# A state-space convolution over 128 channels: the old channel's state decay on VectorE alone, in place in PSUM, and a new order of work on four engines

### What is the reference?

```python
def _get_kernel(log_dt, C, log_A_real, A_imag, length):       # H=128 channels, N=64 states
    Cc = C[..., 0] + 1j * C[..., 1]
    dt = jnp.exp(log_dt)
    A = -jnp.exp(log_A_real) + 1j * A_imag
    dtA = A * dt[:, None]
    P = dtA[:, :, None] * jnp.arange(length, dtype=jnp.float32)
    Cs = Cc * (jnp.exp(dtA) - 1.0) / A
    return 2.0 * jnp.einsum('hn,hnl->hl', Cs, jnp.exp(P)).real

def cond(u, length, log_dt, C, log_A_real, A_imag, D):        # u is x: (128, 128, 2048)
    mask = (jnp.arange(Lq) < length[:, None]).astype(u.dtype)
    u_m = u * mask[:, None, :]
    kernel = _get_kernel(log_dt, C, log_A_real, A_imag, Lq)
    y = irfft(rfft(u_m, n=2 * Lq) * rfft(kernel, n=2 * Lq), n=2 * Lq)[..., :Lq]
    return (y + u_m * D[:, None]) * mask[:, None, :]

out = x + cond(x, lengths, log_dt, C, log_A_real, A_imag, D)
```

### Which lines change?

For the old channel, VectorE now does the whole state update: one operation adds the scaled state to the projection in place in PSUM (`old_scale`), and two operations on 64 partitions each add the exchanged halves and write `state_f` (`old_turn`). ScalarE's rotation and GpSimd's sum stay for the new channel alone. The old projections have one PSUM bank instead of two, and the bank that is freed (`ps_mat`) takes the transposes of the powers and the kernel row. The low part of the readout goes from VectorE to GpSimd (`readout_lo`). GpSimd forms the powers of channel k+4 instead of k+3 in step k, and the readout products first in the step; the tables of four channels are made in a second buffer (`tab_next`), in parts, and copied over. The angle and magnitude tables are spread in smaller parts over the steps. The per-chunk loops are replaced by a written-out order of a step on TensorE, VectorE, ScalarE and GpSimd. Semaphores are separate for the old and the new channel.

```diff
-        ps_old = [ctx.enter_context(nc.psum_tensor(f"ps_old{i}", [P, 512], F32)) for i in range(2)]
...
-                def next_state(d, old):
-                    n, p = rotation_no(k, d, old), place(d, old)
-                    eng.wait_ge(scaled, n + 1)
-                    eng.wait_ge(rotated, n * 2 + 2)
-                    eng.tensor_tensor(SF[:, p, :], Tr[:, p, :], Zr[:, p, :], ALU.add).then_inc(s_next, 1)
-
-                def state_lo(d, old):
-                    p = place(d, old)
-                    eng.wait_ge(s_hi, state_no(k, d, old) + 1)
-                    eng.tensor_tensor(S[:, p, 1, :], SF[:, p, :], S[:, p, 0, :].bitcast(F32), ALU.subtract).then_inc(s_split, 1)
...
-                def rotate(d, old):
-                    p, src = place(d, old), place(*source(k, d, old)[1:])
-                    r = u if old else (u + 1) % UNROLL
-                    if not old and d == 1:
-                        eng.wait_ge(s_first, k + 2)
-                        if first(k):
-                            eng.wait_ge(lam_ready, LAM_FIRST)
-                        elif u >= 2:
-                            eng.wait_ge(lam_ready, quad_of(q) * 4 + (LAM_FIRST + 2 if u == 3 else LAM_FIRST))
-                    else:
-                        eng.wait_ge(s_next, rotation_no(*source(k, d, old)) + 1)
-                    for half in (slice(0, N), slice(N, P)):
-                        other = slice(N, P) if half.start == 0 else slice(0, N)
-                        eng.activation(Zr[half, p, :], SF[other, src, :], ACT.Copy, scale=lam[other, r, 1:2]).then_inc(rotated, 1)
-
...
-                def scale(d, old):
-                    p, src = place(d, old), place(*source(k, d, old)[1:])
-                    r = u if old else (u + 1) % UNROLL
-                    if old and d == 0:
-                        eng.wait_ge(old_projected, k + 1)
-                    if not old and d == 1:
-                        eng.wait_ge(s_first, k + 2)
-                        if first(k):
-                            eng.wait_ge(lam_ready, LAM_FIRST)
-                        elif u >= 2:
-                            eng.wait_ge(lam_ready, quad_of(q) * 4 + (LAM_FIRST + 2 if u == 3 else LAM_FIRST))
...
-                    projected = ps_old[u % 2] if old else ps_new[(u + 1) % 2]
-                    eng.scalar_tensor_tensor(Tr[:, p, :], SF[:, src, :], lam[:, r, 0:1], projected[:, P * d:P * (d + 1)],
-                                             ALU.mult, ALU.add).then_inc(scaled, 1)
...
+        ps_mat = ctx.enter_context(nc.psum_tensor("ps_mat", [P, 512], F32))
         ps_new = [ctx.enter_context(nc.psum_tensor(f"ps_new{i}", [P, 512], F32)) for i in range(2)]
-        ps_old = [ctx.enter_context(nc.psum_tensor(f"ps_old{i}", [P, 512], F32)) for i in range(2)]
+        ps_old = ctx.enter_context(nc.psum_tensor("ps_old", [P, 512], F32))
...
+            def next_tables(quad):
+
+                eng.wait_ge(staged, quad * TABLE_STEPS)
                 eng.wait_ge(lam_ready, quad * 4 + (LAM_FIRST - 4))
-                for _ in channel_tables(eng, quad, quad):
-                    pass
+                eng.tensor_tensor(live_waited[:, :], half_pi[:, :], half_pi[:, :], ALU.add)
+                eng.tensor_copy(tab[:, :, :, :], tab_next[:, :, :, :]).then_inc(tables_live, 1)
 
             gen_step = sem("gen_step")
 
-            def matrices(h, r, quad):
-
-                for _ in outer(eng, prod, gen_step, h * 6 - 6, backward(r), X, r, AA - 1):
-                    yield
-                eng.wait_ge(gen_step, h * 6 - 3)
-                eng.wait_ge(tables_ready, quad * 2 + 2)
-                for _ in outer(eng, prod, gen_step, h * 6 - 3, Qf[:, r % 2, :], XG, r, AA):
-                    yield
+            def powers_product(h, r, quad, i):
+
+                if i == 0:
+                    eng.wait_ge(tables_live, quad + 1)
+                outer(eng, prod, i, X, r, AA - 1).then_inc(gen_step, 1)
+
+            def powers_sum(h, r):
+
+                eng.wait_ge(gen_step, h * 6 - 4)
+                outer_sum(eng, prod, backward(r), AA - 1).then_inc(gen_step, 1)
+
...
+                r3 = (u + 3) % UNROLL
+                quad3 = 0 if first(k) else QUADS - 1 if q is None else q if u == 0 else q + 1
+                quad4 = 0 if first(k) else QUADS - 1 if q is None else q + 1
+
+                def readout_part(i):
+                    if exists(k, 3):
+                        if i < 2:
+                            readout_product(k + 3, r3, quad3, i)
+                        elif i == 2:
+                            readout_sum(k + 3, r3)
+                        else:
+                            readout_skip(k + 3, r3)
+
+                def powers_part(i):
+                    if exists(k, 4):
+                        if i == 0:
+                            eng.wait_ge(splits, PROLOGUE_GROUPS.index((True, 1)) + (SPLIT_CREDIT + 1) if first(k)
+                                        else group_no(k - 1, 4) + (SPLIT_CREDIT + 1))
+                        if i < 2:
+                            powers_product(k + 4, u, quad4, i)
+                        else:
+                            powers_sum(k + 4, u)
+
+                def new_sum(d):
+                    if has(k, d, False):
+                        p = place(d, False)
+                        eng.wait_ge(new_scaled, new_no(k, d) + 1)
+                        eng.wait_ge(new_rotated, new_no(k, d) * 2 + 2)
+                        eng.tensor_tensor(SF[:, p, :], Tr[:, p, :], Zr[:, p, :], ALU.add).then_inc(new_next, 1)
+
+                def old_lo(d):
+                    if has(k, d, True):
+                        p = place(d, True)
+                        eng.wait_ge(old_hi, old_no(k, d) + 1)
+                        eng.tensor_tensor(S[:, p, 1, :], SF[:, p, :], S[:, p, 0, :].bitcast(F32), ALU.subtract).then_inc(old_split, 1)
+
+                def new_lo(d):
+                    if has(k, d, False):
+                        p = place(d, False)
+                        eng.wait_ge(new_hi, new_state_no(k, d) + 1)
+                        eng.tensor_tensor(S[:, p, 1, :], SF[:, p, :], S[:, p, 0, :].bitcast(F32), ALU.subtract).then_inc(new_split, 1)
+
+                def readout_lo():
+                    if exists(k, 3):
+                        eng.wait_ge(q_hi, k + 4)
+                        eng.tensor_tensor(Q[:, r3, 1, 0:NQ], Qf[:, r3 % 2, 0:NQ], Q[:, r3, 0, 0:NQ].bitcast(F32),
+                                          ALU.subtract).then_inc(q_split, 1)
+
+                def tables(d):
+
+                    if q is not None:
+                        s = 4 * u + d
+                        if s == 0:
+                            arguments(q + 2)
+                        if s == 12:
+                            for i in range(2):
+                                stage_products(q + 2, i)
+                        if s in (13, 14):
+                            for j in range(2):
+                                stage_gains(q + 2, 2 * (s - 13) + j)
+                        if s == 15:
+                            for i in range(2):
+                                stage_readout(q + 2, i)
 
...
+                readout_part(0)
+                tables(0)
+                readout_part(1)
+                readout_part(2)
+                tables(1)
+                readout_part(3)
                 if u == 0 and q is not None:
-                    tables(q + 1)
+                    next_tables(q + 1)
+                new_lo(0)
+                new_sum(1)
+                old_lo(0)
+                powers_part(0)
+                tables(2)
+                readout_lo()
+                new_lo(1)
+                old_lo(1)
+                new_sum(2)
+                powers_part(1)
+                new_lo(2)
+                tables(3)
+                old_lo(2)
+                new_sum(3)
+                powers_part(2)
+                new_lo(3)
...
+                def new_rotation(d):
+                    if has(k, d, False):
+                        if d == 1:
+                            eng.wait_ge(s_first, k + 2)
+                            if first(k):
+                                eng.wait_ge(lam_ready, LAM_FIRST)
+                            elif u >= 2:
+                                eng.wait_ge(lam_ready, quad_of(q) * 4 + (LAM_FIRST + 2 if u == 3 else LAM_FIRST))
+                        else:
+                            eng.wait_ge(new_next, new_no(k, d - 1) + 1)
+                        p, src = place(d, False), place(d - 1, False)
+                        for half, other in ((slice(0, N), slice(N, P)), (slice(N, P), slice(0, N))):
+                            eng.activation(Zr[half, p, :], SF[other, src, :], ACT.Copy,
+                                           scale=lam[other, (u + 1) % UNROLL, 1:2]).then_inc(new_rotated, 1)
+
+                def old_state_hi(d):
+                    if has(k, d, True):
+                        p = place(d, True)
```

(206 more changed lines are left out.)

463 lines of the change are left out of this document (240 added, 223 removed).

### What did one profiled run look like?

How to read it: one execution, slowest core, us unless ns; L and a number is a source line. 1 busy time by engine, 2 the same in 40 slices (tenths; PEclk the granted TensorE clock), 3 DMA queues, 4 the chain that set the end, 5 groups by cost and what they waited for, 6 DMA issues and landing times.

```text
span 1786.3 us, 48909 instructions
## 1 busy us (share of the span) xinstructions
PE 1642.6 (92%) x12804; PEld 1573.5 (88%) x12804; DVE 1274.6 (71%) x3351; ACT 1365.2 (76%) x3605; POOL 1388.5 (78%) x2947
## 2 busy tenths in 40 slices
PE   3999999999999999999999999999999999999998
PEld 2889898888898898988988988988989889889888
DVE  6677776777776777767777767777677777677775
ACT  3777777778777777777777777777777777777776
POOL 4787787787788777878877887778788778878775
PEclk9999999999999999999999999999999999999999
DMA  2355555565455444545544554445455445545554
GB/s 88 117 183 167 179 175 176 179 174 176 167 185 181 170 173 177 184 162 185 177 174 161 189 186 161 182 171 182 161 186 184 165 167 185 183 161 185 171 180 155
DMA packets 81186, 306.60 MB, mean 172 GB/s; under 512 B 10897, under 2 KB 48402, under 8 KB 48530
## 3 DMA queue, kind: packets, MB, share of 16 engines
q1 hardware_dynamic: 81170, 306.42, 50.6%
HBM read 167.90 MB, written 138.48 MB: 172 GB/s over the span
## 4 chain that ended last, share of the span: by engine, by line
PE 24%; issue 21%; DVE 20%; POOL 15%; ACT 14%; DVEq 2%; DMA 2%; POOLq 1%; ACTq 1%; SPq 0%
PE ps_y L846 14%; POOL state_f L435 5%; ACT state_rotated L555 5%; DVE state_scaled L795 4%; PE ps_split L872 4%; DVE readout L723 4%; POOL state L440 4%; PE ps_old L846 2%; DVE u1lo L715 2%; ACT toeplitz_proj_k L516 2%; POOL readout_f L295 2%; POOL prod L291 2%; PE ps_new L846 2%; DVE u2lo L715 2%; DVE red L610 2%
## 5 line engine op out<-in xcount | busy, mean ns | idle before, releaser
L555 ACT ACTIVATE state_rotated<-state_f,lam 64x128 f32<-64x128 f32 x1536 | 614.6, 400 | 39.2
L435 POOL TENSOR_TENSOR state_f<-state_scaled,state_rotated 128x128 f32<-128x128 f32 x768 | 350.4, 471 | 242.8 <-DVE state_scaled L795 211.8
L440 POOL TENSOR_TENSOR state<-state_f,state 128x128 fp32r<-128x128 f32 x896 | 428.6, 497 | 104.4 <-ACT state L564 104.4
L846 PE MATMUL ps_y<-readout,state 128*128 128x256 f32 x2688 | 422.2, 288 | 1.7 <-POOL state L440 1.6
L564 ACT ACTIVATE state<-state_f 128x128 fp32r<-128x128 f32 x896 | 248.0, 306 | 202.4 <-POOL state_f L435 191.2
L846 PEld LDWEIGHTS ps_y<-readout,state 128*128 128x128 f32 x2688 | 371.1, 190 | 12.4 <-POOL state L440 2.2
L808 DVE COPY_PREDICATED x<-mask,ps_y 128x512 f32<-128x512 uint8 x508 | 373.6, 735 | 9.8 <-issue 3.5
L872 PE MATMUL ps_split<-ident,x 128*128 128x128 f32 x2048 | 312.6, 281 | 19.2 <-DVE toeplitz_proj_k L715 12.5
L872 PEld LDWEIGHTS ps_split<-ident,x 128*128 128x128 f32 x2048 | 218.6, 142 | 36.2 <-DVE toeplitz_proj_k L715 29.7
L846 PE MATMUL ps_y<-toeplitz_proj_k,u0hi 128*128 128x256 f32 (+1 forms) x1024 | 183.8, 272 | 0.8 <-DMA toeplitz_proj_k<-k_pad 0.8
L846 PE MATMUL ps_y<-toeplitz_proj_k,u3hi 128*128 128x256 f32 (+1 forms) x1024 | 183.4, 271 | 0.0
(11 more groups left out here) (172 smaller groups left out, 3696.9 us busy)
## 6 DMA issues: line engine op xcount, KB each, us to landing
x<-in_x SPq DMA_DIRECT2D x128, 1024.0 KB, 5.4
out<-x SPq DMA_DIRECT2D x127, 1024.0 KB, 4.4
toeplitz_proj_k<-k_pad SPq DMA_DIRECT2D x256, 128.0 KB, 4.1
k_pad<-toeplitz_proj_k SPq DMA_DIRECT2D x128, 32.0 KB, 2.0
out<-x SPq DMA_DIRECT2D x1, 640.0 KB, 4.6
out<-x SPq DMA_DIRECT2D x3, 128.0 KB, 2.2
c_in<-in_L_cond_C SPq DMA_DIRECT2D x1, 64.0 KB
k_pad<-zero SPq DMA_DIRECT2D x1, 64.0 KB, 11.4
```

What stands on the lines that cost most here:

```text
L435: eng.tensor_tensor(SF[:, p, :], Tr[:, p, :], Zr[:, p, :], ALU.add).then_inc(s_next, 1)
L440: eng.tensor_tensor(S[:, p, 1, :], SF[:, p, :], S[:, p, 0, :].bitcast(F32), ALU.subtract).then_inc(s_split, 1)
L555: eng.activation(Zr[half, p, :], SF[other, src, :], ACT.Copy, scale=lam[other, r, 1:2]).then_inc(rotated, 1)
L846: ins = eng.matmul(dst, lhs[i == 2], rhs[i == 1], start=first and i == 0, stop=i == 2, skip_group_check=True)
```

### How fast was the old version?

| what | value |
|---|---|
| time, median of 3 | 1787.17 us (1783.9 to 1787.62) |
| profiled execution, its own time | 1788.03 us |
| span of the profile | 1786.3 us |
| TensorE matmul, 12804 | 1642.6 us busy, 92% |
| VectorE, 3351 | 1274.6 us, 71% |
| ScalarE, 3605 | 1365.2 us, 76% |
| GpSimd, 2947 | 1388.5 us, 78% |
| DMA | 172 GB/s over the span |

### What was predicted before the run?

The prediction took TensorE to bound the kernel, with only its idle time to win. From 1787 us it took 80 for the readout wait and 5 for the bank, added 13 for new waits: 1715 us, range 1690 to 1775.

### What happened to the run time?

The edit saved 7.3% of the run time.

The kernel after takes 1655.68 us (median of 4, 1654.41 to 1656.84) against 1787.28 us before: ratio 0.9267, 95% interval 0.9251 to 0.9284, so 131.6 us or 7.3% less.

The account below looks back on a forecast made before the run.

Parts of the forecast that it names:

- TensorE bounds the kernel and what can be won is its idle time: Whole kernel: TensorE busy 1642.6 of 1786.3 us at full granted clock, number of matmuls unchanged; only its idle time can shrink.
- 80 us for the readout wait, 5 for the bank: TensorE's waits for the readout's low part and a split bank, listed as 80.5 and 10.9 us: savings of 80 and 5.
- 13 us for new short waits on VectorE and the single bank: Loss term: 13 us added for new short waits on VectorE's denser queue and the single bank of the old projections.
- Readout products first in the step take the wait away: Reordered products, low part on GpSimd and an own PSUM bank should remove most of the 80.5 us readout wait.
- The low part on GpSimd: 128 readout low parts move: GpSimd gains about 0.78 us each, 100 us; VectorE loses 588 ns each, 75 us.
- The moved loads: ScalarE loses 305 us; GpSimd loses 179, gains 100; VectorE gains 251, loses 75, going from 1274.6 to about 1450 us.
- The way to the other side that the forecast named: VectorE's fixed order delays state or split results about 0.9 us in each of 128 steps: about 1815 us; slower, chance 0.15.

### Why the forecast had the direction and missed the size

The main cause of the measured outcome: in the loop TensorE no longer waits for anything. A step went from 13.62 to 12.50 us, in which TensorE is busy without a gap (12.47 of 12.47 us), because each operand is there when TensorE asks for it. The fullest step is not what differs: no other engine had more than 12.04 us to do in the four steps compared before the change, and 12.12 us after it, and yet those steps took 12.95 to 14.47 us before. So lower loads per step do not explain the gain: the waits went with the new order of work, and room in every step is what this order needs to stay packed. Three things take part, and each is needed, as three runs show in which it alone is missing:

- the old channel's decay off ScalarE and GpSimd: without it the new order took 1733 us instead of 1656, for one step in four, with 12.68 us of ScalarE and 12.32 us of GpSimd work, took 14.96 us, with waits for states;
- VectorE's table work spread over ten chunks, to make room for that decay: with the work clumped the new order took 1740 us, one step in four asking VectorE for 14.1 us and taking 15.4 in the mean, part of it by a lower granted clock (0.984 over the span);
- the order of the step on all four engines, with the early readout, the staged tables and the own bank of the transposes: with the decay and the spreading but the old order the kernel took 1758 us.

On the old order the decay on VectorE alone made the kernel slower, 1809 against 1785 us at a granted clock of 0.973, where in the new order it saves 77. The parts are not additive, and no single one explains the 131.6 us. Which of the last 102 us belongs to TensorE's order, which to the readout's lead, the staged tables or the own bank was not separated.

Point by point:

- "TensorE bounds the kernel and what can be won is its idle time": right. In the forecast, though, its 1642.6 us of busy time stood as fixed. They fell to 1610.2. A wait costs more than the idle time listed: before, the group of transposes of the powers lost 0.91 us a step from start to start (1.02 us to its first matmul, 0.11 unhindered), of which 0.75 us is listed as idle; the rest is the last matmul before it running out, which counts as busy.
- "80 us for the readout wait, 5 for the bank": this step failed, by its size: these two terms of the sum were too small. The listed waits were read over 1500 us, that is 110 of the steps, and went into the sum without being scaled to the span, and the bank's 10.9 us as 5. All listed waits there, 93.8 us, are 0.85 us a step or 107 us in 125 steps. From start to start it was 1.12 us a step, 140 us. The readout's share was 0.91 us a step, 114 us in all and not 80. The bank's was about 0.24 us a step at the transposes of the input, 30 us in all and not 5.
- "13 us for new short waits on VectorE and the single bank": this term failed too, as the waits did not come. No wait of TensorE is listed from 200 to 1600 us. 72 us of gain were forecast; 22 for the scaling and for the listed waits left out (107 against the 85 taken), 13 for these waits and 33 for what the listed idle time leaves out (140 against 107), less 6 lost outside the loop, bring it to 134 us; the spans differ by 133.6.
- "Readout products first in the step take the wait away": only as part of the whole. On the old order, with the readout made and split early, its wait went, and the kernel took 1798 us, as state and output waits of 63 us took its place. With only GpSimd's part early it took 1950 us, and the wait grew.
- "The low part on GpSimd": this counts for 17 us. With it back on VectorE the new order took 1673 us, without a readout wait; it buys time on VectorE (1528.4 against 1556.5 us busy) rather than an earlier readout.
- The moved loads: forecast were, in us, ScalarE 1365.2 - 305 = 1060 (measured 1066.8) and GpSimd 1309 (measured 1319.3), and both were right. VectorE was to be 1450 us and was 1528.4. The half-state operations took 347 ns instead of 330, 13 us in 762. Most of the rest is in operations that read nothing but SBUF: the kernel row's low part went from 450 to 782 ns, 42 us in 128. Its free room, 15% by the forecast, was 8%.
- The way to the other side that the forecast named, that VectorE's fixed order makes results late by 0.9 us a step, about 1815 us: not in the kernel after. The decay on VectorE did something like it on the old order, where the kernel took 1809 us with 56.2 us of waits for outputs that VectorE hands over late, but in one step of four, and with part of the loss in the clock. The mean load of an engine, 85% forecast, does not show this; the load of the fullest step does there, 14.98 us where TensorE needs 12.5.

### What carries over to other kernels?

Where one engine is to be kept packed, add up the work of each other engine step by step, over the longest cycle of the loop (here four steps), not over the span: an engine busy for 79 to 87% of the span still stalled everything in its one full step. This sum is a first check and no proof of room: the kernel before had no step over 12.04 us in the four compared, and TensorE stalled in all of them, as results came after it had asked for them. Moving work to another engine pays only with the periodic work there spread, and with the order of all engines fitted to it; a single part of such a rewrite, tried alone, can look like a loss. Size a wait by the start-to-start time against an unhindered step, scaled to the whole span; the listed idle time is too small.

### What did the runs show of the hardware?

Stalls of TensorE cost its clock as well in some runs. In the run with the decay alone on the old order it idled 2.08 us up to 929.04 us; within 2 us of its restart the granted clock fell, then stood at half (1.2 of 2.4 GHz), and was full again at 935 us. Stretches of that run, same columns:

```profile
926.00:929.00 3.00, 0.96 (x9) 0.75 (x7) 2.84 (x10) 1.34 (x5) 1.89 (x4) 1.00 0.62 191
929.00:931.00 2.00, 1.96 (x14) 1.96 (x15) 1.93 (x6) 1.53 (x5) 1.83 (x5) 0.83 0.84 250
931.00:933.00 2.00, 2.00 (x8) 1.71 (x7) 1.91 (x5) 1.27 (x4) 0.60 (x2) 0.50 0.63 262
933.00:935.00 2.00, 2.00 (x13) 1.76 (x13) 1.92 (x6) 1.90 (x7) 1.21 (x2) 0.82 0.00 0
935.00:937.00 2.00, 2.00 (x20) 2.00 (x19) 1.18 (x6) 0.97 (x3) 1.16 (x3) 1.00 0.00 0
```

A matmul of 512 columns into ps_new lasted 0.63 us at half the clock (at 931.91 us) and 0.39 us at the full one (at 916.62 us). The step's matmuls were busy for 14.27 us against 12.64 in its neighbour: 1.6 us on top of the 2.08. The length of a stall alone does not decide this. In the kernel before 29 stalls were of 1.3 to 1.4 us, and the clock stayed full from 150 to 1785 us; with VectorE's table work in one chunk of the new order a stall of 1.25 us came 29 times, and the clock fell after 13 of them. What else decides it stays open. The Trainium skill, "TensorE: Matmul & The Clock Gate", Part 1, tells of a gate that passes half the clock after TensorE was idle and all of it once it has been busy; this trace agrees, with 1.00, 0.50 and 1.00.

Second, VectorE took longer over an operation with two SBUF operands while GpSimd was busy. All instructions of one line in the kernel after, 820 to 870 us:

```profile
L867 DVE TENSOR_TENSOR readout_real<-readout_f,readout x4: 417/866/1029, 826.9 to 864.4; 64x256 fp32r<-64x256 f32 x4
```

These are the shortest, the median and the longest of one and the same operation. In the run with the readout's low part back on VectorE, those of its executions with GpSimd idle for over 80% of their time took 416 ns in the mean (64 of them), those with GpSimd busy for over 80% took 743 (33). The scaling, which reads one operand from PSUM, took, sorted likewise in the kernel after, 336 and 348 ns, and the new half-state operations, which read PSUM too, 344 and 347: they lose little. The Trainium skill, "SBUF — State Buffer", section "SBUF: two separate sides", has a port pair that VectorE, on an operation with two SBUF inputs, and GpSimd, on one that reads SBUF, hold in turn for a whole instruction. The trace agrees in that VectorE's operation is prolonged, with up to 1029 against 417 ns; it does not show which engine held the ports.
